# Sparse attention: shorter updates of the threshold guess, the bad-row flag read inside the second, and TensorE's constant matmuls placed anew

## What was changed

The bracket of two ends (`low`, `high`) becomes one other point, replaced by the last guess when the count's error changes its sign. Guesses and errors of all rounds are kept (`point`). The first update has 7 operations in place of 14, the later ones 11 in place of 14, and the load of the flag stands between the two parts of the second one. Constant matmuls: between the scores only for tiles below 7 (before: all from tile 2), and ahead of the cuts of tiles 0 to 6 nine and then one each (before: only ahead of those above 6, which stay).

```diff
+    WARM_SCORES = 7
+    WARM_FIRST = 9
...
+    NEAR = 13.0
+    BEYOND = 2.0
...
-                    if exists(s, -1):
+                    if exists(s, -1) and j < WARM_SCORES:
                         warm(score_ps[j % SB][:], 1)
...
+                if j <= SECOND_MIX_AT:
+                    warm(score_ps[j % SB][:], WARM_FIRST if j == 0 else 1)
                 pe.wait_ge(above_ready, GT * b + j + 1)
...
-            def new_guess(local, s, r, k):
...
+            def first_move(local, s, r):
+
+                now, after = point[r][:, 0], point[r][:, 1]
                 at, off = now[:, 0, :], now[:, 1, :]
+                dve.wait_ge(counted, ROUNDS * GT * s + GT)
+                dve.wait_ge(guess_set, s + 1)
+                local.then_wait(dve.tensor_scalar(off, signs[:, r, 0, :], -0.5, CW / 2 - MIDDLE, ALU.mult, ALU.add))
+                local(dve.tensor_tensor(far[:], off, off, ALU.mult))
+                local.then_wait(dve.tensor_tensor(move[:], off, spacing[:, bass.ds(s * GT, GT)], ALU.mult))
+                local.then_wait(dve.scalar_tensor_tensor(far[:], far[:], NEAR, move[:], ALU.is_gt, ALU.mult))
+                dve.tensor_tensor(after[:, 0, :], at, far[:], ALU.add).then_inc(guess_ready, 1)
+                local(dve.tensor_scalar(other[:, 1, :], off, -BEYOND, None, ALU.mult))
+                local(dve.scalar_tensor_tensor(other[:, 0, :], move[:], 1.0 + BEYOND, at, ALU.mult, ALU.add))
+
+            def bracket(local, s, r, k):
+
+                now, last = point[r][:, k], point[r][:, k - 1]
+                off = now[:, 1, :]
                 dve.wait_ge(counted, ROUNDS * GT * s + GT * (k + 1))
...
                 local.then_wait(dve.tensor_scalar(off, signs[:, r, k, :], -0.5, CW / 2 - MIDDLE, ALU.mult, ALU.add))
...
+                local(dve.tensor_tensor(far[:], off, off, ALU.mult))
+                local.then_wait(dve.tensor_tensor(product[:], off, last[:, 1, :], ALU.mult))
+                local(dve.scalar_tensor_tensor(far[:], far[:], NEAR, off, ALU.is_gt, ALU.mult))
+                local.then_wait(dve.tensor_scalar(crossed[:], product[:], 0.0, None, ALU.is_lt))
+                local.then_wait(dve.copy_predicated(other[:], crossed[:].unsqueeze(1).to_broadcast([P, 2, GT]), last))
+                local.then_wait(dve.tensor_tensor(span[:], now, other[:], ALU.subtract))
+
+            def next_move(local, s, r, k):
+
+                now, after = point[r][:, k], point[r][:, k + 1]
+                local.then_wait(dve.reciprocal(move[:], span[:, 1, :]))
+                local.then_wait(dve.tensor_tensor(move[:], move[:], far[:], ALU.mult))
+                local.then_wait(dve.tensor_tensor(move[:], move[:], span[:, 0, :], ALU.mult))
+                dve.tensor_tensor(after[:, 0, :], now[:, 0, :], move[:], ALU.subtract).then_inc(guess_ready, 1)
...
-            def settle(local, b, ring):
+            def look(local, b):
                 dve.wait_ge(bad_summed, b + 1)
                 dve.wait_ge(max_ready, b + 1)
                 local.then_wait(dve.tensor_copy(bad_rows[:], bad_ps))
                 local.then_wait(dve.tensor_reduce(bad_any[:], bad_rows[:], AX_X, ALU.max))
-                some = dve.value_load(bad_any[0:1, 0:1], min_val=0, max_val=2 * P)
+                return dve.value_load(bad_any[0:1, 0:1], min_val=0, max_val=2 * P)
+
+            def settle(some, b, ring):
                 with dve.If(some > 0):
                     exact(ring)
                 dve.drain().then_inc(threshold_ready, 1)
...
                     if has_scores and j == UPDATE_AT:
-                        new_guess(local, s, r, 0)
+                        first_move(local, s, r)
...
                 if has_scores:
-                    new_guess(local, s, r, 1)
+                    bracket(local, s, r, 1)
                 if has_tops:
-                    settle(local, b, b_ring)
+                    some = look(local, b)
+                if has_scores:
+                    next_move(local, s, r, 1)
+                if has_tops:
+                    settle(some, b, b_ring)
...
                 if has_scores:
-                    new_guess(local, s, r, 2)
+                    bracket(local, s, r, 2)
+                    next_move(local, s, r, 2)
                 local.wait()
```

More of the change, by code:

```diff
@@ L831, in attend_a @@
     MIDDLE = TOPK - 4.5
-    REACH = 24.0
+    NEAR = 13.0
+    BEYOND = 2.0
     with Stage(nc, name) as st:
@@ L844, in attend_a @@
         number = st.sbuf("number", [P, GT])
-        guess = [st.sbuf(f"guess{r}", [P, 2, GT]) for r in range(RING)]
-        low = st.sbuf("low", [P, 2, GT])
-        high = st.sbuf("high", [P, 2, GT])
+        point = [st.sbuf(f"point{r}", [P, ROUNDS + 1, 2, GT]) for r in range(RING)]
+        other = st.sbuf("other", [P, 2, GT])
         span = st.sbuf("span", [P, 2, GT])
         move = st.sbuf("move", [P, GT])
-        mask = st.sbuf("mask", [P, 3, GT], I32)
+        far = st.sbuf("far", [P, GT])
+        product = st.sbuf("product", [P, GT])
+        crossed = st.sbuf("crossed", [P, GT], I32)
         top = st.sbuf("top", [P, GT, 8])
@@ L1087, in count @@
                     act.wait_ge(counted, ROUNDS * GT * s + GT * k + j - 1)
-                act.activation(sign[j % 2][:], score[r][:, j, :], ACT.Sign, bias=guess[r][:, 0, j:j + 1], scale=-1.0,
+                act.activation(sign[j % 2][:], score[r][:, j, :], ACT.Sign, bias=point[r][:, k, 0, j:j + 1], scale=-1.0,
                                accum_out=signs[:, r, k, j:j + 1]).then_inc(counted, 1)
@@ L1162, in set_guess @@
             def set_guess(g, r):
-                pool.tensor_copy(guess[r][:, 0, :], first_guess[:, bass.ds(g * GT, GT)]).then_inc(guess_set, 1)
+                pool.tensor_copy(point[r][:, 0, 0, :], first_guess[:, bass.ds(g * GT, GT)]).then_inc(guess_set, 1)
             def step(s, si, m):
@@ L1188, in store_score @@
                                   accum_out=row_max[:, r, j:j + 1]).then_inc(score_stored, 1)
-            def new_guess(local, s, r, k):
-                now = guess[r]
+            def first_move(local, s, r):
+                now, after = point[r][:, 0], point[r][:, 1]
                 at, off = now[:, 0, :], now[:, 1, :]
+                dve.wait_ge(counted, ROUNDS * GT * s + GT)
[7 more added lines that the diff above has]
+                local(dve.scalar_tensor_tensor(other[:, 0, :], move[:], 1.0 + BEYOND, at, ALU.mult, ALU.add))
@@ L1194, in new_guess @@
+            def bracket(local, s, r, k):
+                now, last = point[r][:, k], point[r][:, k - 1]
+                off = now[:, 1, :]
                 dve.wait_ge(counted, ROUNDS * GT * s + GT * (k + 1))
-                if k == 0:
-                    dve.wait_ge(guess_set, s + 1)
                 local.then_wait(dve.tensor_scalar(off, signs[:, r, k, :], -0.5, CW / 2 - MIDDLE, ALU.mult, ALU.add))
-                local(dve.tensor_scalar(mask[:, 0, :], off, 0.0, None, ALU.is_gt))
-                local(dve.tensor_scalar(mask[:, 1, :], off, 0.0, None, ALU.is_le))
@@ L1200, in new_guess @@
[L1200 to L1222, removed]
@@ L1223, in new_guess @@
-                dve.copy_predicated(at, mask[:, 2, :], move[:]).then_inc(guess_ready, 1)
+                local(dve.tensor_tensor(far[:], off, off, ALU.mult))
[3 more added lines that the diff above has]
+                local.then_wait(dve.copy_predicated(other[:], crossed[:].unsqueeze(1).to_broadcast([P, 2, GT]), last))
@@ L1229, in count_last @@
                     dve.wait_ge(guess_ready, ROUNDS * (b + 1))
-                dve.tensor_scalar(above[j % MB][:], score[ring][:, j, :], guess[ring][:, 0, j:j + 1], 0.0,
+                dve.tensor_scalar(above[j % MB][:], score[ring][:, j, :], point[ring][:, LAST, 0, j:j + 1], 0.0,
                                   ALU.is_gt, ALU.add, accum_out=number[:, j:j + 1]).then_inc(above_ready, 1)
```

## The computation

```python
scores = jnp.einsum('bhqd,bhkd->bhqk', q, k) / math.sqrt(DK)
topk = max(1, int((1.0 - SPARSITY) * s))        # 51 of 512
top_vals, _ = jax.lax.top_k(scores, topk)
threshold = top_vals[..., -1:]
sparse_scores = scores * (scores >= threshold)
max_score = jnp.max(sparse_scores, axis=-1, keepdims=True)
exp_scores = jnp.exp(sparse_scores - max_score)
attn = exp_scores / (jnp.sum(exp_scores, axis=-1, keepdims=True) + 1e-09)
out = jnp.einsum('bhqk,bhkd->bhqd', attn, v)
```

## Baseline

| what | value |
|---|---|
| median of three runs | 3583.81 us |
| the profiled execution's own time | 3572.05 us |
| its span in the trace | 3569.8 us |
| mean granted TensorE clock | 0.917 of full speed |
| TensorE busy in the span | 3005.7 us, 84% |
| VectorE busy | 2552.0 us, 71% |
| ScalarE busy | 2135.0 us, 60% |
| ScalarE idle before its counts (L1088) | 334.4 us, of it 312.1 us until VectorE's new guess (L1223) |
| constant matmuls into the turned banks (L988) | 855, 249.3 us |

### Profiler output for the unedited kernel

One profiled execution on the slowest core, in us unless ns is written; L12 is line 12 of the kernel. 1 busy time (PEld: TensorE's weight loads), 2 busy tenths in 40 slices (PEclk: granted clock), 3 DMA queues, 4 the chain that ended last, 5 costly groups with the idle time before them and its releaser, 6 DMA issues. The chain is left out here.

```text
span 3569.8 us, 54739 instructions
## 1 busy us (share of the span) xinstructions
PE 3005.7 (84%) x14007; PEld 1361.6 (38%) x14007; DVE 2552.0 (71%) x7119; ACT 2135.0 (60%) x5392; POOL 518.1 (15%) x892
## 2 busy tenths in 40 slices
PE   4468878788887887878888689979999999977999
PEld 2023323233232332323323333336666666643333
DVE  5678888898989898888995654436666666657333
ACT  4657777777777777777773433335555555543333
POOL 4000000000000000000000100004444444430000
PEclk9578989889898898988988899989999999999999
DMA  2100000000000000000000000001111111110000
GB/s 89 35 14 7 14 8 14 14 8 14 7 14 14 8 14 7 14 14 8 14 0 24 33 0 0 0 18 47 42 46 44 42 42 47 42 47 0 6 9 9
DMA packets 63505, 74.07 MB, mean 21 GB/s; under 512 B 11152, under 2 KB 53184, under 8 KB 62496
## 3 DMA queue, kind: packets, MB, share of 16 engines
q1 hardware_dynamic: 63264, 71.72, 7.4%
HBM read 46.52 MB, written 8.39 MB: 15 GB/s over the span
## 5 line engine op out<-in xcount | busy, mean ns | idle before, releaser
L1088 ACT ACTIVATE attend_a_sign<-attend_a_score,attend_a_guess 128x512 bf16<-128x512 f32 x1536 | 1086.7, 712 | 334.4 <-DVE attend_a_guess L1223 312.1
L981 PE MATMUL attend_a_score_psum<-attend_a_above,a_minus_big 128*128 128x512 bf16 x512 | 239.6, 468 | 256.2 <-DVE attend_a_top L1234 158.3
L1653 ACT ACTIVATE attention_b_prob<-attention_b_score_psum,attention_b_neg_max 128x512 f32<-128x512 f32 (+3 forms) x512 | 263.8, 524 | 306.6 <-DVE attention_b_neg_max L1688 306.6
L1293 DVE SCALAR_TENSOR_TENSOR attend_a_score<-attend_a_score,attend_a_threshold 128x512 f32<-128x512 f32 x512 | 380.6, 748 | 51.6 <-DVEq L1288 51.6
L1760 POOL TENSOR_TENSOR attention_b_prob<-attention_b_prob,attention_b_inverse 128x512 f32<-128x512 f32 (+3 forms) x512 | 354.8, 719 | 410.3 <-DVE attention_b_inverse L1693 410.3
L1230 DVE TENSOR_SCALAR_CACHE_REDUCE attend_a_above<-attend_a_score,attend_a_guess 128x512 bf16<-128x512 f32 x512 | 369.5, 736 | 62.4 <-PE attend_a_score_psum L982 29.9
L600 DVE TENSOR_TENSOR f_experts_scaled<-f_experts_act_out,f_experts_spread_psum 128x512 f32<-128x512 f32 x256 | 176.1, 688 | 308.3 <-ACT f_experts_act_out L571 308.1
L1187 DVE TENSOR_SCALAR_CACHE_REDUCE attend_a_score<-attend_a_score_psum 128x512 f32<-128x512 f32 x512 | 350.5, 687 | 52.7 <-PE attend_a_score_psum L968 51.3
L571 ACT ACTIVATE f_experts_act_out<-f_experts_hidden_psum,f_b 128x512 f32<-128x512 f32 x256 | 175.8, 687 | 343.4 <-PE f_experts_hidden_psum L519 343.4
L1234 DVE MAX8 attend_a_top<-attend_a_score_psum 128x8 f32<-128x512 f32 x512 | 354.3, 695 | 0.0
L1008 PE MATMUL attend_a_turned_psum<-main_ident,attend_a_score 128*128 128x128 f32 x2048 | 337.3, 287 | 0.0
(11 more groups left out here) (282 smaller groups left out, 4606.5 us busy)
## 6 DMA issues: line engine op xcount, KB each, us to landing
attention_b_xn<-b_xn_T SPq DMA_DIRECT2D x64, 256.0 KB
attention_b_weights<-in_b_weights SPq DMA_DIRECT2D x64, 192.0 KB, 2.5
attend_a_query<-query_parts SPq DMA_DIRECT2D x288, 32.0 KB
attend_a_key<-key_parts SPq DMA_DIRECT2D x288, 32.0 KB
f_w_T<-in_w_T SPq DMA_DIRECT2D x4, 1280.0 KB
attention_b_weights_out<-in_b_weights SPq DMA_DIRECT2D x64, 64.0 KB, 1.9
key_parts<-project_a_key_cut SPq DMA_DIRECT2D x8, 384.0 KB, 2.5
query_parts<-project_a_query_cut SPq DMA_DIRECT2D x8, 384.0 KB, 2.5
```

The lines of the kernel that those rows point to most:

```text
L981: pe.matmul(score_ps[j % SB][:], w["minus_big"][:], above[j % MB][:], start=True, stop=False)
L1088: act.activation(sign[j % 2][:], score[r][:, j, :], ACT.Sign, bias=guess[r][:, 0, j:j + 1], scale=-1.0, accum_out=signs[:, r, k, j:j + 1]) ...
L1293: dve.scalar_tensor_tensor(score[ring][:, j, :], score[ring][:, j, :], threshold[:, ring, j:j + 1], score[ring][:, j, :], ALU.is_ge, ALU.m ...
L1653: act.activation(held(a, k), scored(a, k), ACT.Exp, bias=neg_max[:, a, k:k + 1], scale=-1.0, accum_out=total[:, a, k:k + 1]).then_inc(exp_ ...
```

## A guess before measuring

VectorE was taken to set the pace. The terms summed to 2.65 us a step, 85 us in 32 steps, of which 75 us were kept for possible new waits: 3509 us, range 3475 to 3550.

## Timing with the edit

The kernel needs nearly the same time, 0.48% less.

The changed kernel took 3561.32 us, the median of six runs (3544.95 to 3615.09), against 3580.26 us for the kernel before (six runs): a ratio of 0.9952 with a 95% interval of 0.993 to 0.9975. (The ratio leaves out the run of 3615.09 us, which lay more than 1.5% above the fastest.) The change is faster by 19 us, about half a per cent and clear of noise, where 75 us were forecast, and the time lies outside the range. The profiled execution of the changed kernel is the longest of its six, so its lines are read step by step and not for its total.

A forecast was written before the change was run, and what follows sets the result against it.

The forecast's parts named there:

- VectorE sets the pace: Where the change acts, VectorE works almost without a gap, about 55 us for each of the 32 groups of heads.
- the first update: On VectorE, seven operations, three of them waited for, should take about 0.95 us in place of 1.90: 0.95 us saved.
- Constants ahead of the first cuts: Warming matmuls keep TensorE off 1.2 GHz between the cuts; most of VectorE's 0.77 us wait a step goes: 0.5 us.
- The second update: On VectorE, eleven operations with nearly as many waits should take about 2.1 us in place of 2.43: 0.35 us saved.
- The third: VectorE's third update was to save the same as the second, 0.35 us.
- Bad rows: Strongest way to end slower: ten or more tiles with bad rows, some 13 us of exact search each, about 3640 us.
- the flag: Four update operations, 0.9 us, between load and branch, against 1.5 us idle; about 0.5 us wait for the sum: 0.3 gained.
- ScalarE mostly waits for VectorE: ScalarE, which counts for the guesses, mostly waits for VectorE; shortening VectorE's queue shortens the step unless something else ends last.
- The constants between the scores: Fewer constants between TensorE's scores should take a little off the wait of 1.1 us a step: 0.2 us.

## Review

### Why the prediction was wrong

**The main cause.** The change moves the load of the bad-row flag into the second update, so the guess is ready 1.2 us later. ScalarE begins its third round of counts at the guess and stores the row maxima after three of them; TensorE needs those maxima for the first tile that it turns. In a step with an undisturbed clock its wait there grew by the same 1.2 us, from 0.59 to 1.79 us (over all steps between 400 and 1750 us, to 1.37 and 1.25 us on average in the two traces of the change). With the store moved up by two counts and nothing else altered, the wait was 0.45 us and the kernel took 3506.84 us, against 3554.80 us for the change beside it. So that one gap cost 48 us: nearly all of the miss, 3561.32 us against the 3509 us forecast. With the gap closed the other way, by putting the flag back behind the update, the wait was 0.45 us too, and the kernel took 3518.97 us.

**How 1.2 us in a step became that much.** In two ways, both in the traces. First, even at full clock TensorE starts late on the 16 pairs in which VectorE keeps one tile and stores the next group's scores, and VectorE waits for scores: that stretch took 22.25 us with the gap, 21.20 us without. Second, TensorE's clock: after the idle time and the first turned tiles it fell to 1.2 GHz in some steps, and a stretch of the same 116 matmuls took 33.00 us at a mean granted clock of 0.64. Stretches of 30 us or more came in 6 of 27 steps in one trace and in 4 in another; with the store moved up there were none. The clock also fell in other parts of the step, in the marks and ranks and just before the first keep, which were together 1.2 to 1.3 us a step longer in these two traces than with the store moved up.

The Trainium skill ("TensorE: Matmul & The Clock Gate", section "What's actually happening") says that the throttled state is the default and that activity releases it. The traces agree in part: behind waits of 1.8 us the clock fell in some of these stretches, behind 0.45 us none had a mean below 0.98. But without the constants ahead of the first cuts it stayed up behind all 27 waits of 1.81 us.

Both traced executions of the change lie above its median, so their shares of the two ways are not those of the median. An estimate comes from the untraced executions: one of the change had a mean granted clock of 0.948, as those with the store moved up had (0.948 to 0.953), and took 3536.67 us, 30 us more than 3506.84; a late start of 1.05 us in each of some 30 steps would give 32 us. The executions nearest the median (3554.8 us) had 0.936 to 0.938. So some 30 of the 48 us go to the late start and some 18 us to the clock.

**What was argued right.** VectorE sets the pace when nothing disturbs it, and the first update was to fall from 1.90 to 0.95 us; it took 0.96 us. Constants ahead of the first cuts were to keep TensorE at 2.4 GHz there and save another 0.5 us; with the gap gone, VectorE's marks and ranks with the first update among them took 22.14 us in place of 23.64, 1.50 us less against 1.45 us forecast for the two. The second update was to fall from 2.43 to 2.1 us; with the flag put back behind it, it took 2.06 us. The third was to give 0.35 us; the end of the step, from the last store to the next mark, fell by 0.58 us (4.37 to 3.79). Bad rows did not multiply: one tile took the exact search before and after. (The price of such a tile was put too low: 13 us is the search itself, but from the choice to the first keep that step took 27.91 us, some 22 us more than its neighbours.)

**The step that failed.** The prediction counted 0.3 us gained for the flag: load and branch were thought to overlap with four operations of the update, and only VectorE's own wait of 0.5 us for the sum of bad rows was set against that. That wait was 0.57 us in an undisturbed step, near enough (1.21 us on average in the first trace, with the clock low). But the load held VectorE for 0.69 us before the first of the four operations, so load and operations did not overlap. With 0.27 us at the branch, VectorE stood idle for 1.53 us around the flag, as long as before (1.5 us). From the choice of thresholds to the first keep it took 4.73 us on average with the flag behind the update, and 5.07 us with the flag inside and the gap gone, a loss of 0.3 us on VectorE alone. And the prediction did not follow the guess any further: it noted that ScalarE mostly waits for VectorE and took it for slack, without asking what else stands in ScalarE's queue behind that wait. That part cost the 48 us.

**The constants between the scores** were sized too small. Fewer of them were to give 0.2 us a step; with the gap gone, the stretch of 16 keeps and stores fell from 22.32 to 21.19 us. That they account for most of it is argued: no run has the gap gone and all constants. With the gap and a full clock, putting them all back made the stretch 23.83 us in place of 22.25 and the kernel slower still (3605.42 us). The shorter updates and the moved flag alone, with all of TensorE's constants as before the change, took 3647.79 us.

**The sum.** Forecast were 2.65 us a step and 75 us in all. With the store moved up the mean step fell by 3.49 us (55.68 to 52.19), and the time by 69 us (3575.54 to 3506.84). So near to 3509 us it came partly by luck: the constants between the scores gave more than forecast, the flag gave nothing, and a stage that was left alone took some back. In the traces, from the first to the last instruction on a stage's tiles, attention A fell by 93.2 us (1851.8 to 1758.6 us), and attention B, whose code is the same, rose by 17.3 us (791.5 to 808.8 us). Attention B was longer in every trace of a changed kernel, 799.4 to 808.8 us in seven. Whether that is chance or comes from the change is open.

### What to carry to other kernels

Idle time of an engine is slack only for what it waits for; work for a third engine may stand in the same queue behind that wait, and then, as here, a guess that comes 1.2 us later is a gap 1.2 us longer elsewhere, and 48 us in the whole. Before moving an operation, write down for every engine that its result releases what the next instructions in that queue are and who waits for them. A matmul engine kept awake by constants has weak spots, and a change that shortens a step can open one: look at the granted clock by stretch, not at its mean or the busy share. The busy share of TensorE was 85% both in the execution of 3613.0 us and in that of 3493.3 us; the Trainium skill ("Trainium Kernel Development and Optimization", section "Performance Expectations") calls matmul busy time a bad metric for how close a kernel is to roofline. These two shares agree: they tell nothing of the 120 us between the executions.

### What the runs showed of the hardware

A load of one value into VectorE's register holds up VectorE's next operation even if that operation doesn't need the value: 0.69 us idle between the reduction that makes the flag and the reciprocal behind the load, in each of 24 steps (16.9 us). Of that the load itself is recorded at 0.31 us (ns: shortest, median, longest of 32), and two short instructions on the register fill most of the rest:

```profile
L1291 DVEq TENSOR_LOAD <-attend_a_bad_any x32: 303/308/554, 182.7 to 1960.5; - x32
```

The Trainium skill ("DMA: Bandwidth & Descriptors", section "Latency and other measured facts") gives a floor of about 600 ns for a tensor load. The record of this one, from on-chip memory, is half of that; only the whole idle time of 0.69 us reaches the figure.

TensorE's clock could stay low while the records show the engine nearly always busy: 30.92 of 33.00 us at a mean granted clock of 0.64. With constants kept between all scores, such stretches (30 us or more) came in one of 27 steps in place of six and four.

A gap need not lower the clock: without the constants ahead of the first cuts, the wait of 1.81 us stood in every step and the stretch of 16 keeps and stores stayed at full clock and 22.25 us, while the marks and ranks ran at a mean of 0.72. Nor does a short gap keep the clock up everywhere: with the flag put back and a wait of 0.45 us in every step, the clock before the first keep was 0.69 to 0.74 in 9 of 27. What decides in which steps a gap costs the clock is left open.
